# Expert tiles in the order routing opened them, with the gathers and the second layer run among the later tiles

## The diff under test

The table now lists the tiles in the order in which the groups opened them. All that group g reads is then within the first `tiles_before(g)` = 2g + 9 tiles. A `Plan` of 34 positions of four slots each replaces the two loops: 23 tiles, 8 MLP jobs and 3 empty positions, in one pipeline for hidden chunks, with shared banks for transposes and outputs. The gathers of group g start once its 2g + 9 tiles are stored, and not before the slot that the plan names. The norms and attention steps of layer 1 hang on slots of the plan. The second expert's rows are gathered without an add into y_second, and VectorE adds them in one instruction. Other parts: the scaling of a tile's result is one VectorE instruction in place of four; the weights of the MLP are prepared two steps per tile; x2T has two buffers and hid three in place of four.

```diff
--- before.py
+++ after.py
...
-                    nc.tensor.matmul(acc[0:EXPERTS, 128:128 + P], before[:, GB, :], ones_r[:, :], start=True, stop=True)
-                    nc.tensor.matmul(acc[:, 320:320 + EXPERTS], ones_r[:, :], before[:, GB, :], start=True, stop=True)\
+                    nc.tensor.matmul(acc[0:OPENINGS, 128:130], flat(counts[:, 1:, :]), ones_r[:, 0:2], start=True, stop=True)
+                    nc.tensor.matmul(acc[0:OPENINGS, 130:132], flat(counts[:, 0:GROUPS, :]), ones_r[:, 0:2], start=True, stop=True)
+                    nc.tensor.matmul(acc[0:OPENINGS, EXPERT], expert_row[:, :], ones[0:1, 0:1], start=True, stop=True)
+                    nc.tensor.matmul(acc[:, COUNTED], ones_r[:, :], counts[:, GROUPS, :], start=True, stop=True)\
...
+                    own(nc.vector.tensor_scalar(tiles_at[1][:, :], tiles_at[0][:, :], ROUND, None, ALU.add))
+                    own(nc.vector.tensor_scalar(tiles_at[2][:, :], tiles_at[1][:, :], ROUND, None, ALU.subtract))
+                    nc.vector.tensor_copy(told[:, 0:1], acc[0:OPENINGS, EXPERT])
+                    nc.vector.scalar_tensor_tensor(out=told[:, 1:2], in0=acc[0:OPENINGS, EXPERT], scalar=float(REGION // TILE),
+                                                   in1=tiles_at[2][:, 2:3], op0=ALU.mult, op1=ALU.add)
+                    nc.vector.tensor_tensor(opened[:, :], tiles_at[2][:, 0:1], tiles_at[2][:, 2:3], ALU.subtract).then_inc(t_tiles, 1)
+                    nc.vector.memset(told[:, 2:3], 1.0)
...
                     dve.wait_ge(t_start, 1)
-                    own(nc.vector.tensor_copy(starts[:, :], acc[0:1, 300:300 + 2 * EXPERTS]))
...
-                    nc.vector.tensor_scalar(table[:, 0, :], tile_of[:, :], EXPERTS - 1.0, None, ALU.min)
+                    own(nc.vector.tensor_copy(place[:, :], acc[0:OPENINGS, START]))
+                    nc.vector.tensor_scalar(lies_at[:, :], iota_tile[:, :], place[:, 0:1], opened[:, 0:1], ALU.is_equal, ALU.mult)\
...
-class Slot:
...
-    NORM = 2
-    TURN = 3
-    SCORES = 4
-    PROB = 7
-    OUT = 8
-    MLP_NORM = 12
-    MLP_TURN = 14
-    UP = 15
-    DOWN = 19
-    ADD = 23
-    PER_GROUP = 8
-    COUNT = PER_GROUP * (GROUPS - 1) + ADD + 1
...
+def tiles_before(g):
+
+
+    return 2 * (g + 1) + EXPERTS - 1
+
+
+class Plan:
+
+
+    JOBS = ([("tile", j) for j in range(18)] + [("mlp", 0), ("tile", 18), ("tile", 19), ("mlp", 1), ("tile", 20), ("mlp", 2),
+            ("tile", 21), ("tile", 22), ("mlp", 3), ("mlp", 4), None, ("mlp", 5), None, ("mlp", 6), None, ("mlp", 7)])
+    AT = {job: p for p, job in enumerate(JOBS) if job}
+    POSITIONS = FCH * len(JOBS)
+    GATHER_EVERY, GATHERED = 9, 8
+    FIRST_PREPARED, LORA = 2, {(4, 3): 0, (6, 3): 1}
+
+    def __init__(self):
+        self.gather, self.stat, self.norm, self.turn, self.scores, self.prob, self.out, self.mlp_norm = ({} for _ in range(8))
+        for g in range(GROUPS):
+            stored = FCH * (self.AT["tile", tiles_before(g) - 1] + 1) + 4
+            self.gather[g] = max(stored, self.gather[g - 1] + self.GATHER_EVERY) if g else stored
+            self.stat[g] = self.gather[g] + self.GATHERED
+            self.norm[g] = self.stat[g] + 2
+            wide = int(g < 5)
+            self.turn[g] = self.clear_of(2, self.norm[g] + 1 + wide)
+            self.scores[g] = self.turn[g] + 1 + wide
+            self.prob[g] = self.scores[g] + 3 + wide
+            self.out[g] = self.clear_of(1, self.prob[g] + 1 + wide)
+            self.mlp_norm[g] = FCH * (self.AT["mlp", g] - 2) + 1
+
+    def clear_of(self, c, s):
+
+        return s + 1 if s % FCH == c else s
+
+    def job(self, p):
+
+        return self.JOBS[p] if 0 <= p < len(self.JOBS) and self.JOBS[p] else (None, None)
+
+    def chunk(self, s):
+
+        kind, n = self.job(s // FCH)
+        return kind, n, s % FCH
+
+    def earlier(self, p):
+
+        return next((self.JOBS[q] for q in range(p - 1, -1, -1) if self.JOBS[q] and (q - p) % 2 == 0), (None, None))
+
+    def turns(self, s):
+
+
+        kind, n = self.job(s // FCH + 2) if s % FCH == 2 else (None, None)
+        return [(kind, n)] * (kind is not None) + [("attention", g) for g in range(GROUPS) if self.turn[g] == s]
+
+    def groups(self, step, s):
+
+        return [g for g in range(GROUPS) if step[g] == s]
+
+
+PLAN = Plan()
...
+                turn_read = {"tile": x_ready, "mlp": m_xT, "attention": a_xT}
+                out_read = {"tile": yo_ready, "attention": a_added}
+                turned_last, out_last = [], []
+
+                def turn(kind, n, p):
+
+                    if turned_last:
+                        last, k = turned_last.pop()
+                        pe.wait_ge(turn_read[last], k + 1)
+                    turned_last.append((kind, n))
+                    if kind == "tile":
+                        pe.wait_ge(xs_in[n % BUFS], 16 * (n // BUFS + 1))
+                    elif kind == "mlp":
+                        pe.wait_ge(m_xn, n + 1)
+                    else:
+                        pe.wait_ge(a_xn, n + 1)
+                    for b in range(GB):
+                        rows = xs[n % BUFS][:, b, 0:DIM] if kind == "tile" else (xn2 if kind == "mlp" else xn1)[:, b, :]
+                        mm = nc.tensor.transpose(turn_ps[:, b * P:(b + 1) * P], rows, ident[:, :])
+                    mm.then_inc({"tile": x_turn, "mlp": m_turn, "attention": a_turn}[kind], 1)
...
+                def down(s):
+                    kind, n, c = PLAN.chunk(s)
+                    p, i = s // FCH, s % AHEAD
+                    y = y_ps[p % 2]
+                    if c == 0 and kind:
+                        was, k = PLAN.earlier(p)
+                        if was == "tile":
+                            pe.wait_ge(y_out, k + 1)
+                        if was == "mlp":
+                            pe.wait_ge(x_done, k + 1)
...
+                def out_free(kind, n):
+
+                    if out_last:
+                        last, k = out_last.pop()
+                        pe.wait_ge(out_read[last], k + 1)
+                    out_last.append((kind, n))
...
+                turn("tile", 0, 0)
+                turn("tile", 1, 1)
+                for s in range(AHEAD):
+                    up(s)
+                for s in range(PLAN.POSITIONS):
+                    p, c = divmod(s, FCH)
+                    down(s)
+                    up(s + AHEAD)
+                    if c == 1 and PLAN.job(p - 1)[0] == "tile":
+                        back(PLAN.job(p - 1)[1])
+                    for kind, n in PLAN.turns(s):
+                        turn(kind, n, p + 2)
+                    if (p, c) in PLAN.LORA:
+                        lora(PLAN.LORA[p, c])
+                    for g in PLAN.groups(PLAN.scores, s):
+                        pe.wait_ge(lora_used, 2)
                         pe.wait_ge(a_xT, g + 1)
...
+                def gelu(s):
+                    kind, n, c = PLAN.chunk(s)
+                    i = s % AHEAD
+                    if kind == "tile":
+                        act.wait_ge(hid_mm, n * FCH + c + 1)
+                        op = nc.scalar.activation(hid[i][:, :], hid_ps[i][:, :], ACT.Gelu, bias=expert_bias(n, c))
+                        if not high_from_dve(c):
+                            op = nc.scalar.activation(hid_hi[i][:, :], hid_ps[i][:, :], ACT.Gelu, bias=expert_bias(n, c))
+                        op.then_inc(gelu_ready, 1)
+                    if kind == "mlp":
+                        act.wait_ge(prepared, 1)
+                        act.wait_ge(up_mm, n * FCH + c + 1)
+                        nc.scalar.activation(hid[i][:, :], hid_ps[i][:, :], ACT.Gelu, bias=b_fc[:, c:c + 1]).then_inc(mlp_gelu, 1)
...
+                turned("tile", 0, 0)
+                turned("tile", 1, 1)
+                for s in range(AHEAD):
+                    gelu(s)
+                for s in range(PLAN.POSITIONS):
+                    p, c = divmod(s, FCH)
+                    if c == 0 and PLAN.job(p - 1)[0] == "tile":
+                        result(PLAN.job(p - 1)[1])
+                    gelu(s + AHEAD)
+                    for kind, n in PLAN.turns(s):
+                        turned(kind, n, p + 2)
+                    for g in PLAN.groups(PLAN.scores, s):
...
-                    for b in range(GB):
-                        op = nc.vector.tensor_scalar(yo[j % 2][:, b, :], out_ps[:, b * DIM:(b + 1) * DIM],
-                                                     xs[j % BUFS][:, b, DIM:DIM + 1], None, ALU.mult)
-                    op.then_inc(yo_ready, 1)
+                    nc.vector.tensor_tensor(yo[j % 2][:, :, :], out_ps[:, :].rearrange("p (b d) -> p b d", b=GB),
+                                            xs[j % BUFS][:, :, DIM:DIM + 1].to_broadcast([P, GB, DIM]), ALU.mult).then_inc(yo_ready, 1)
...
+                turned(0, 0)
+                turned(1, 1)
+                for s in range(AHEAD):
+                    split(s)
+                for s in range(PLAN.POSITIONS):
```

(189 more changed lines are left out.)

242 lines of the change are left out of this document (66 added, 176 removed).

## The program it belongs to

```python
# layer 0, experts (x of the norm: T = 4096 tokens)
logits = x @ router_w.T
top_v, top_i = jax.lax.top_k(logits, 2)
rw = jax.nn.softmax(top_v, axis=-1)
combine = jnp.zeros((T, E)).at[jnp.arange(T)[:, None], top_i].add(rw)
h = jax.nn.gelu(jnp.einsum('th,efh->etf', x, w1) + b1[:, None, :], approximate=False)
y = jnp.einsum('etf,ehf->eth', h, w2) + b2[:, None, :]
out = jnp.einsum('eth,te->th', y, combine)
# layer 1, attention
query = image @ Wq + bq; key = text @ Wk + bk; value = text @ Wv + bv
weights = softmax(query @ key.T * scale)
attended = weights @ value
# layer 1, MLP (weights fake-quantised, LoRA terms merged)
x = x + gelu(norm(x) @ W_fc.T + b_fc) @ W_proj.T + b_proj
```

## The kernel as it stood

| | |
|---|---|
| median of 3 runs | 947.45 us (944.23 to 949.88) |
| the profiled execution, its own time | 946.35 us |
| its span in the trace | 944.6 us |
| PE (TensorE) busy | 785.9 us, 83% |
| DVE (VectorE) busy | 635.3 us, 67% |
| ACT (ScalarE) busy | 527.7 us, 56% |
| POOL (GpSimd) busy | 420.6 us, 45% |
| mean granted clock of TensorE | 0.915 |

### Its profile

How to read it: one execution, slowest core, us unless ns; L and a number is a source line. 1 busy time by engine, 2 the same in 40 slices (tenths; PEclk the granted TensorE clock), 3 DMA queues, 4 the chain that set the end, 5 groups by cost and what they waited for, 6 DMA issues and landing times. The chain is left out here.

```text
span 944.6 us, 14572 instructions
## 1 busy us (share of the span) xinstructions
PE 785.9 (83%) x4406; PEld 659.4 (70%) x4406; DVE 635.3 (67%) x1947; ACT 527.7 (56%) x950; POOL 420.6 (45%) x638
## 2 busy tenths in 40 slices
PE   5899999999989999999899883999999214766778
PEld 4679888778778787888788672778878113545665
DVE  3778888788898888888887631878888212343332
ACT  1756665666656666666566452777777102443443
POOL 0035366556565665565654740000000468777710
PEclk8979999999999999999999976999999655887779
DMA  7523023233142232422411147667675212222201
GB/s 183 152 68 115 12 93 103 68 124 85 52 129 83 98 97 65 127 77 59 133 51 47 35 117 262 215 216 253 226 248 166 50 22 31 40 36 37 37 16 34
DMA packets 51014, 95.93 MB, mean 102 GB/s; under 512 B 13828, under 2 KB 33863, under 8 KB 46055
## 3 DMA queue, kind: packets, MB, share of 16 engines
q1 hardware_dynamic: 39511, 86.88, 29.8%
q0 software_dynamic: 11264, 8.43, 5.1%
q10 hardware_dynamic: 192, 0.06, 0.0%
HBM read 73.51 MB, written 46.52 MB: 127 GB/s over the span
## 5 line engine op out<-in xcount | busy, mean ns | idle before, releaser
L1048 POOL TENSOR_TENSOR prob<-expd,inv 128x464 f32<-128x464 f32 (+1 forms) x256 | 144.7, 584 | 174.8 <-DVE inv L843 164.1
L1674 POOL DMA_INDIRECT x_sb<-slot_outputs,slot_of_token x64 | 100.2, 1565 | 163.4 <-DMA slot_outputs<-yo 145.1
L602 PEld LDWEIGHTS acc<-vals,probT 120*128 120x128 f32 x1024 | 134.1, 191 | 7.3 <-issue 0.9
L602 PE MATMUL acc<-vals,probT 120*128 120x128 f32 x1024 | 135.2, 275 | 0.7 <-issue 0.7
L765 ACT ACTIVATE vals<-val_ps 116x512 f32<-116x512 f32 x128 | 76.4, 597 | 83.4 <-PE val_ps L550 83.3
L557 PE MATMUL probT_ps<-ident,prob 128*120 128x128 f32 x512 | 80.1, 279 | 33.8 <-POOL prob L1048 32.7
L861 DVE TENSOR_TENSOR keys_lo<-key_ps,keys_hi 128x464 fp32r<-128x464 f32 x123 | 78.2, 636 | 41.7 <-ACT keys_hi L781 41.5
L787 ACT ACTIVATE expd<-shifted 128x480 f32<-128x480 f32 x128 | 77.1, 602 | 42.4 <-DVE shifted L853 42.4
L840 DVE TENSOR_REDUCE total<-expd 128x4 f32<-128x464 f32 (+1 forms) x256 | 89.8, 392 | 9.6 <-issue 5.1
L853 DVE TENSOR_TENSOR shifted<-score_ps,top 128x464 f32<-128x464 f32 (+1 forms) x256 | 92.4, 403 | 4.4
L760 ACT ACTIVATE probT<-probT_ps 120x512 f32<-120x512 f32 x128 | 76.3, 596 | 34.0 <-PE probT_ps L557 33.4
(11 more groups left out here) (326 smaller groups left out, 1884.9 us busy)
## 6 DMA issues: line engine op xcount, KB each, us to landing
w<-expert_rows SPq DMA_DIRECT2D x23, 1026.5 KB, 5.8
slot_outputs<-in_x SPq DMA_DIRECT2D x96, 211.0 KB
expert_rows<-expert_split SPq DMA_DIRECT2D x16, 512.0 KB, 3.7
xs<-slot_rows SPq DMA_DIRECT2D x23, 258.0 KB, 2.7
slot_outputs<-yo SPq DMA_DIRECT2D x23, 256.0 KB, 2.0
slot_rows<-in_x SPq DMA_DIRECT2D x15, 258.0 KB, 4.1
vals<-vipa_scratch SPq DMA_DIRECT2D x128, 8.0 KB
expert_in<-in_w1T SPq DMA_DIRECT2D x8, 256.0 KB, 2.7
```

Source lines behind the costliest of these rows:

```text
L602: mm = nc.tensor.matmul(acc[:, b * DIM:(b + 1) * DIM], probT[:, h * TOK:(h + 1) * TOK], vals[s % 2][:, h * DIM:(h + 1) * DIM], start=(s == ...
L1048: op = nc.gpsimd.tensor_tensor(out, part, bcast(inv[:, u % 2, seg, :], n), ALU.mult)
L1674: nc.gpsimd.indirect_dma_start(x[:, g * GB + b, :], None, ys_dram[:, :], bass.IndirectOffsetOnAxis(ap=kept.slot_of[:, g, i:i + 1], axis=0) ...
```

## On the chip

The edit saved 7.1% of the run time.

| | before | changed |
|---|---|---|
| median | 947.8 us (944.23 to 949.88, 4 runs) | 880.27 us (876.35 to 882.35, 4 runs) |
| ratio to before | | 0.9286, 95% interval 0.9241 to 0.9331 |
| profiled execution, its time and span | 946.35, 944.6 us | 876.35, 874.6 us |
| mean granted clock of TensorE | 0.915 | 0.961 |

The account below looks back on a forecast made before the run. TensorE bounds the tiles to 740 us; no single engine bounds the 205 us behind. 740 + 92 us of layer 1 work = 832, plus 20 idle and 8 for softmax and waiting steps: span 860, predicted 862 us, between 843 and 888.

Parts of the forecast that it names:

- two reasons in one breath: From 740 us on: layer 1's TensorE work moves between tiles (92 us at full clock), and gathers (118 us) hide behind tiles.
- puts this work between tiles, where TensorE is at full clock: Layer 1, first groups: TensorE's work from the 205 us behind the tiles moves between tiles; 92 us at full clock.
- 92 us for layer 1 at full clock: TensorE's work from 740 to 944.6 us, counted at full clock: 6.3 x 0.50 + 77.9 x 0.74 + 35.7 x 0.88.
- the mixed stage: Tiles with layer 1's work between them, TensorE at full clock; never idle, the end would be 832 us.
- 20 behind the last tile: TensorE idle after the last tile: some 57 us of last-group work, which five kept-back MLP jobs fill only in part.
- 8 for the softmax and steps that wait for their slots: Layer 1 among tiles: two 1.28 us table loads per softmax between Gelus, and steps waiting in slot order; 8 us more.
- 57: After the last tile: last group's gathers 15 us, landing 3 to 4, statistics, and 33 from its norm to the end.
- The strongest counter-case: Gathers beside tiles take 30 us a group, eight groups each halt all engines 15 us: 952 us; no chance of its own.

## Review

### Why the prediction was right, and which of its steps failed

**Direction and size.** Forecast were 862 us with 843 to 888, and 880.3 us were measured against 947.8 us. The range holds, by 8 us at its upper end; the centre is 18 us too low.

**The main cause.** The gathers and the first statistics of layer 1 now run beside the tiles, and that alone carries the overlap's gain. The forecast gave two reasons in one breath: GpSimd's gathers are hidden behind tiles, and TensorE's work of layer 1 moves between tiles. With the gathers and the statistics behind them begun early (a group every 12 slots; a slot is a quarter of a tile's step, 1.7 us where only tiles run), and all other work of layer 1 left behind the last tile, the kernel took 880.55 us, the same as the changed kernel's 880.3 us. With the gathers held back as well it took 932.0 us. So 51.5 us come from gathers and statistics that start beside the tiles, 15.5 us from the other edits of the same change together (among them a second gather without an add, fewer gathers before the first statistics and the new order of steps, which no run takes apart), and nothing measurable comes from the interleaving, in the schedules as they stood. Neither schedule was the best of its kind. With layer 1 kept behind the tiles, the tiles themselves still ended 12 us late. With layer 1 between the tiles and the norms placed one slot further from their transposes, the kernel took 871.8 us. Which of the two is faster when both are tuned is open. The step "puts this work between tiles, where TensorE is at full clock" named a thing that happens and is not needed: once a group's rows and their statistics are there, layer 1 runs behind the tiles at clock 0.96 to 0.99 (from 790 us on). A group takes 13.4 us there when no gathers are left, and 14.6 to 18.0 us beside them, in place of 20.4 us and a clock of 0.73 in the kernel before. The slow clock of layer 1 came with the waits, not with the place behind the tiles.

Two different loops held the groups back. In the kernel before, its trace puts it on the order of the small steps, since GpSimd made the next group's a_rstd only behind this group's m_rstd: the period was 20.4 us even where no gathers were left. In the run with the gathers held back the plan's order stands, and the loop of gathers, landing and statistics sets 19.1 us; behind the last gather a group takes 13.4 us there too. No run changes that order alone. Between that run's trace and the one with layer 1 behind the tiles lie 46 us: GpSimd begins on the first group's MLP statistics 26 us earlier (764.5 us against 790.4 us), and the seven groups behind it gain another 20 us by their faster pace.

**TensorE's work.** Foreseen were 92 us for layer 1 at full clock. The tiles of the kernel before take 151.6 us at full clock (16.2 us busy at 0.91 from 583 to 600 us, 136.9 us at 1.00 from there to 740 us), so 244 us in all. Measured is 242 us (busy time times clock from 583 us to the end). This step holds.

**The clock.** The forecast took the mixed stage at full clock throughout. The profile has 0.93 in three of the six stretches; busy time is 254 us where the work is 242 us, so 12 us go there. This term stood at nothing in the sum, and it is the largest part of the 18 us. The rows show how: a wait of 4.4 us, then matmuls that start 0.43 us apart in place of 0.23.

```profile
747.15 0.40 PE L1431 MATMUL hid_ps<-xT_lo,w 128*128 128x512 f32 x1
752.00 1.08 PE L1417 MATMUL turn_ps<-ident,xn 128*128 128x128 f32 x4 [4.45 <-DVE xn L1666]
752.74 0.78 PE L1451 MATMUL y_ps<-hid_hi,w 128*128 128x512 f32 x1
753.31 0.63 PE L1452 MATMUL y_ps<-hid_hi,w 128*128 128x512 f32 x1
753.74 0.63 PE L1453 MATMUL y_ps<-hid_lo,w 128*128 128x512 f32 x1
754.16 0.63 PE L1429 MATMUL hid_ps<-xT_hi,w 128*128 128x512 f32 x1
...
757.03 0.40 PE L1453 MATMUL y_ps<-hid_lo,w 128*128 128x512 f32 x1
757.26 0.39 PE L1429 MATMUL hid_ps<-xT_hi,w 128*128 128x512 f32 x1
```

That is about half speed, 1.2 GHz of 2.4. The Trainium skill (TensorE: Matmul & The Clock Gate, "What's actually happening") says that there are just these two states and that the throttled one is the default, which work has to lift. These rows agree: they show two rates, the slow one behind the wait, and the fast one again further into the work.

**The idle time.** Foreseen were 33 us: 5 that the tiles' own stage already had in the kernel before (157 us less 151.6 us of work), 20 behind the last tile, and 8 for the softmax and steps that wait for their slots. Measured are 37 us. But they lie elsewhere. From the last tile's store to the end it took 51 us and not 57, and only 10 us of them are idle. The other 27 us of idle lie before that store, 18.5 us of them waits for xn between 655 and 824 us, among the tiles. That the two totals are within 4 us of one another is in part luck: one term was 10 us too large and the others 14 us too small. With each norm but the last group's one slot further from its transpose the kernel took 871.8 us, with the softmax's exponentials and their table loads left out 875.4 us, with both 865.7 us. So the places of the norms cost 8.5 us, idle time and slow clock behind it together. The table loads and exponentials cost some 5 to 6 us (found twice, alone and beside the other edit, each time near the noise), inside the 8 us that the forecast had for them and for the steps that wait. What is left to 862 us is 4 us, within the spread of the runs. In the trace's terms the 18 us are 12 us of clock, 4 us of idle, 2 us less of work, and 4 us because the profiled execution (876.35 us) was the fastest of four.

**The table loads.** The Trainium skill (ScalarE: Activation LUTs, "What ACT_TABLE_LOAD costs") has about 1283 ns for a load and about 1380 ns of drain besides. The trace agrees with the first, 1283 ns in the mean, and not with the second:

```profile
689.15 0.21 ACT L1575 ACTIVATION_READ_ACCUMULATOR e<-att_ps,top 128x1 f32 x1
689.38 1.28 ACT L1535 ACT_TABLE_LOAD   x1
690.68 0.69 ACT L1535 ACTIVATE hid<-hid_ps,w 128x512 f32<-128x512 f32 x1
```

The load starts 0.02 us behind the step before it, and the Gelu 0.02 us behind the load. The measurement decides: the 17 loads were 22 us of ScalarE, where an estimate with that page's drain would be 45 us.

**The strongest counter-case.** The forecast's way to no gain had the gathers slowed to 30 us a group beside the tiles' DMA traffic, with all engines halted for 15 us each time. In the changed kernel the median time from issue to landing stays at the 3.2 us of the kernel before (7.9 at most, where it was 4.9), and VectorE waits 2.9 us for gathers in all. The halt itself is real, though, where the plan is too tight: with pure tiles and a group's gathers every 9 slots, VectorE stood 19.8 us at their landing, the last tile's store came 27 us later than without gathers beside the tiles, and the kernel took 908.7 us. Every 12 slots, with layer 1 still behind the tiles, it came 12 us later, with 11.3 us of waits of TensorE for the DMA of token rows. In the changed kernel the jobs of layer 1 stretch nine slots to 20 to 27 us, which is about what the gathers need, and TensorE waits 0.6 us for token rows.

### What to carry to other kernels

When a stage behind another is a slow chain, ask first which input makes it one. Here it was enough to bring the gathers and the statistics made from them forward; to interleave the heavy work as well gained nothing more in the schedules that were run. Look also where a chain's period stays the same when a busy engine has nothing more to do: that engine did not set it. Where one engine's helper steps stand in a fixed order among another's, set their spacing from the measured period of the slowest loop (here 18 to 23 us of gathers), since a step that comes a slot too early can halt the other engines behind it. Count TensorE's waits at more than their length: here 37 us of idle, with single waits of up to 4.4 us, came with 12 us of lost clock.

### What the runs showed of the hardware

An indirect gather that adds into float32 rows occupies GpSimd for 1.54 to 1.56 us, the same gather without the add for 0.94 to 0.96 us, each with a gap of 0.30 us behind it. In the changed kernel, most of whose gathers run beside the tiles, the means were 1.65 and 1.02 us.

```profile
L1738 POOL DMA_INDIRECT x_sb<-slot_outputs,slot_of_token x32: 1536/1558/1850, 744.4 to 884.9; - x32
L1741 POOL DMA_INDIRECT y_second<-slot_outputs,slot_of_token x32: 942/956/1169, 752.0 to 892.0; - x32
```

(Least, median and most ns of the kernel with nothing of layer 1 among the tiles.) From issue to landing the changed kernel's gathers took 3.2 us in the median and 7.9 us at most. A table load of ScalarE took 1.28 us with no drain visible behind it.
